# A held table in a fifth unit, layer 1's bias as a row of its weights, and transposes in pairs of banks, in a recommendation tower on one core

### Which function is being tuned?

```python
e = jnp.stack([tbl_0[ids[:, 0]], ..., tbl_25[ids[:, 25]]], axis=1)      # (2048, 26, 128)
combined = jnp.concatenate([e, r_dense_x[:, None, :]], axis=1)          # (2048, 27, 128)
interact = jnp.einsum('bfd,bgd->bfg', combined, combined)
z = interact[:, triu_i, triu_j]                                         # (2048, 351)
h = jnp.concatenate([z, r_dense_x], axis=1)
h = jnp.maximum(h @ W_top1 + b_top1, 0.0)                               # 479 -> 512
h = jnp.maximum(h @ W_top2 + b_top2, 0.0)                               # 512 -> 256
y = h @ W_top3                                                          # 256 -> 1
```

### Which lines change?

Four things change.

1. `EXTRA_UNITS` goes from (1, 3, 5, 7) to (1, 2, 4, 5, 7): five units multiply the added held table, not four. Such a unit has 20 matmuls and 3 one-hot pieces more, and 2 transposes and 2 indirect DMAs less.
2. The transposes of a unit's first half, one bank after each of the tables 0, 2, 4 and 6, come as two banks after table 3 and two after table 5. In the second half three banks come one after the other behind layer 1.
3. Layer 1's bias becomes a 118th row of the last chunk of its weights, with ones in `z_h` and zeros in `z_l`. ScalarE's Relu reads the bank directly, without a bias; VectorE's copy `h1_x = max(bank + bias, 0)` goes, and the low part is made in one operation, `max(bank, 0) - h1_h`. TensorE waits for a bank until the low part is made.
4. In the last unit VectorE makes the second half of `h2`, beside ScalarE.

```diff
         after = {o: [] for o in tables}
-        for w in range(NB):
-            after[2 * w] += [rows[w]]
-        after[5] += [("dense", 0)]
+        after[3] += rows[0:2]
+        after[5] += rows[2:4] + [("dense", 0)]
...
         if whole:
-            after[end - 1] += rows[NB:NB + 1] + l1[:1] + following[:1]
-            after[end] += l1[1:2] + following[1:2] + rows[NB + 1:NB + 2] + l1[2:] + rows[NB + 2:NB + 3]
+            after[end - 1] += l1[:1] + following[:1]
+            after[end] += l1[1:] + following[1:2] + rows[NB:NB + 3]
...
-                    terms = three(w1z_h[:, c - 1, n], w1z_l[:, c - 1, n], *(part[:, c - 1, :] for part in z_of(j)[1:]))
+                    rows = slice(0, z_rows[c - 1])
+                    terms = three(w1z_h[rows, c - 1, n], w1z_l[rows, c - 1, n],
+                                  *(part[rows, c - 1, :] for part in z_of(j)[1:]))
...
                 elif kind == "l1":
-                    pe.wait_ge(h1_high, j * N1 + k - 1)
+                    pe.wait_ge(h1_low, j * N1 + k - 1)
                 elif kind == "l2":
-                    pe.wait_ge(h1_high, j * N1 + 3 + k)
+                    pe.wait_ge(h1_low, j * N1 + 3 + k)
...
+            def bias_ones(j):
+                nc.scalar.copy(z_of(j)[1][96:ZR + 1, ZC - 1, :], ones[96:ZR + 1, :].to_broadcast([ZR + 1 - 96, UC])
+                               ).then_inc(bias_row, 1)
...
                 nc.scalar.copy(dense_of(i)[0][:], dense_cols()).then_inc(dense_high, 1)
+                if is_last(i):
+                    bias_ones(i)
...
                 elif kind == "l1":
-                    act.wait_ge(h1_full, j * N1 + k + 1)
-                    nc.scalar.activation(h1_h[:, k, :], bank_of(j, kind, k), ACT.Relu, bias=b1_sb[:, k:k + 1]
-                                         ).then_inc(h1_high, 1)
+                    act.wait_ge(l1_done, j * N1 + k + 1)
+                    nc.scalar.activation(h1_h[:, k, :], bank_of(j, kind, k), ACT.Relu).then_inc(h1_high, 1)
                 elif kind == "l2" and k == N2 - 1:
-                    for n in range(N2):
+                    for n in range(1 if is_last(j) else N2):
...
+            def bias_zeros(j):
+                dve.wait_ge(bias_row, 3 if is_last(j) else 1)
+                nc.vector.tensor_tensor(z_of(j)[2][96:ZR + 1, ZC - 1, :], ones[96:ZR + 1, :].to_broadcast([ZR + 1 - 96, UC]),
+                                        z_of(j)[1][96:ZR + 1, ZC - 1, :].bitcast(fp32), ALU.subtract).then_inc(bias_row, 1)
...
                 elif kind == "l1":
-                    dve.wait_ge(l1_done, j * N1 + k + 1)
-                    if k == 0:
-                        reached(dve, y_out, 16 * min(j, UNITS - 2))
-                    if k >= 2:
-                        dve.wait_ge(h1_low, j * N1 + k - 1)
-                    nc.vector.tensor_scalar(h1_x[:, k % 2, :], bank_of(j, kind, k), b1_sb[:, k:k + 1], 0.0, ALU.add, ALU.max
-                                            ).then_inc(h1_full, 1)
-                    if k >= 1:
-                        h1_lower(j, k - 1)
-                    if k == N1 - 1:
-                        h1_lower(j, k)
+                    dve.wait_ge(h1_high, j * N1 + k + 1)
+                    nc.vector.scalar_tensor_tensor(h1_l[:, k, :], bank_of(j, kind, k), 0.0, h1_h[:, k, :].bitcast(fp32),
+                                                   ALU.max, ALU.subtract).then_inc(h1_low, 1)
+                elif kind == "l2":
+                    dve.wait_ge(l2_done, j * N2 + k + 1)
+                    nc.vector.tensor_scalar(h2[:, k, :], bank_of(j, "l2", k), b2_sb[:, k:k + 1], 0.0, ALU.add, ALU.max
+                                            ).then_inc(h2_last, 1)
...
-EXTRA_UNITS = (1, 3, 5, 7)
+EXTRA_UNITS = (1, 2, 4, 5, 7)
```

More of the change, by code:

```diff
@@ L195, in dlrm_tower_kernel @@
         gram = sb("gram", [ROWS_UP, PAIR, F, GROUPS], fp32)
-        z_h = sb("z_h", [ZR, ZC, UC], f32r)
-        z_l = sb("z_l", [ZR, ZC, UC], f32r)
+        z_h = sb("z_h", [ZR + 1, ZC, UC], f32r)
+        z_l = sb("z_l", [ZR + 1, ZC, UC], f32r)
         h1_h = sb("h1_h", [128, N1, UC], f32r)
@@ L223, in dlrm_tower_kernel @@
         late_at = placed_at["hot"]
-        for name, shape, dt in (("z_raw", [ZR, ZC, UC], fp32), ("z_h", [ZR, ZC, UC], f32r), ("z_l", [ZR, ZC, UC], f32r),
+        for name, shape, dt in (("z_raw", [ZR, ZC, UC], fp32), ("z_h", [ZR + 1, ZC, UC], f32r), ("z_l", [ZR + 1, ZC, UC], f32r),
                                 ("den_h", [128, S, GROUPS], f32r), ("den_l", [128, S, GROUPS], f32r),
@@ L237, in dlrm_tower_kernel @@
         den_l = sb("den_l", [128, S, GROUPS], f32r)
-        w1z_h = sb("w1z_h", [ZR, ZC, H1], f32r)
-        w1z_raw, w1z_l = raw_and_low("w1z_l", [ZR, ZC, H1])
+        w1z_h = sb("w1z_h", [ZR + 1, ZC, H1], f32r)
+        w1z_raw, w1z_l = raw_and_low("w1z_l", [ZR + 1, ZC, H1])
         w1d_h = sb("w1d_h", [128, H1], f32r)
@@ L245, in dlrm_tower_kernel @@
         ones = sb("ones", [128, 1], fp32)
-        b1_sb = sb("b1_sb", [128, N1], fp32)
         b2_sb = sb("b2_sb", [128, N2], fp32)
-        weight_parts = [tuple(w[:, c, :] for w in (w1z_raw, w1z_h, w1z_l)) for c in range(ZC)]
+        z_rows = [ZR + (c == ZC - 1) for c in range(ZC)]
+        weight_parts = [tuple(w[0:z_rows[c], c, :] for w in (w1z_raw, w1z_h, w1z_l)) for c in range(ZC)]
         weight_parts += [tuple(w[:] for w in (w1d_raw, w1d_h, w1d_l))]
@@ L299, in dlrm_tower_kernel @@
         l1_done = sem("l1_done")
-        h1_full = sem("h1_full")
+        bias_row = sem("bias_row")
         h1_high = sem("h1_high")
@@ L304, in dlrm_tower_kernel @@
         h2_made = sem("h2_made")
+        h2_last = sem("h2_last")
         first_weighed = sem("first_weighed")
@@ L388, in weights @@
                 for c in range(ZC):
-                    sp.dma_start(w1z_raw[:, c, :], w1[c * ZR:(c + 1) * ZR, :]).then_inc(weights_in, 16)
+                    sp.dma_start(w1z_raw[0:ZR, c, :], w1[c * ZR:(c + 1) * ZR, :]).then_inc(weights_in, 16)
+                sp.dma_start(w1z_raw[ZR:ZR + 1, ZC - 1, :], b1[:, :]).then_inc(weights_in, 16)
                 sp.dma_start(w1d_raw[:], w1[PAIRS:PAIRS + D, :]).then_inc(weights_in, 16)
@@ L392, in weights @@
                 sp.dma_start(w3_sb[:], w3[:, :]).then_inc(small_in, 16)
-                sp.dma_start(b1_sb[:], b1[:, :]).then_inc(small_in, 16)
                 sp.dma_start(b2_sb[:], b2[:, :]).then_inc(small_in, 16)
@@ L575, in later @@
                         pe.wait_ge(w_split, NW)
+                        pe.wait_ge(bias_row, 2)
                     for c in range(ZC + 1):
@@ L594, in later @@
                     for c in range(N2):
-                        pe.wait_ge(h2_made, j * N2 + c + 1)
+                        if c == 0:
+                            pe.wait_ge(h2_made, j * N2 + 1)
+                        else:
+                            pe.wait_ge(h2_last, 1)
                         ins = nc.tensor.matmul(o[0:1, :], w3_sb[:, c:c + 1], h2[:, c, :], start=c == 0, stop=c == N2 - 1)
@@ L616, in _ @@
             unit(0)
-            pe.wait_ge(small_in, 48)
+            pe.wait_ge(small_in, 32)
             for i in range(1, UNITS):
@@ L653, in weights_high @@
                 if n == 0:
-                    act.wait_ge(weights_in, 16 * (ZC + 2))
+                    act.wait_ge(weights_in, 16 * (ZC + 3))
                 raw, high, _ = weight_parts[n]
@@ L688, in later @@
                     raw, high, _ = z_of(j)
-                    nc.scalar.copy(high[:, k, :], raw[:, k, :]).then_inc(z_high, 1)
+                    nc.scalar.copy(high[0:ZR, k, :], raw[:, k, :]).then_inc(z_high, 1)
                 elif kind == "l1":
-                    act.wait_ge(h1_full, j * N1 + k + 1)
-                    nc.scalar.activation(h1_h[:, k, :], bank_of(j, kind, k), ACT.Relu, bias=b1_sb[:, k:k + 1]
-                                         ).then_inc(h1_high, 1)
+                    act.wait_ge(l1_done, j * N1 + k + 1)
+                    nc.scalar.activation(h1_h[:, k, :], bank_of(j, kind, k), ACT.Relu).then_inc(h1_high, 1)
                 elif kind == "l2" and k == N2 - 1:
-                    for n in range(N2):
+                    for n in range(1 if is_last(j) else N2):
                         act.wait_ge(l2_done, j * N2 + n + 1)
@@ L725, in _ @@
             nc.scalar.copy(h1_x[:, 1, 0:1], ones[:])
+            bias_ones(0)
             for o in range(3):
@@ L730, in _ @@
             unit(0)
-            act.wait_ge(small_in, 48)
+            act.wait_ge(small_in, 32)
             for i in range(1, UNITS):
@@ L786, in dense_part @@
                 dve.wait_ge(dense_high, i + 1)
+                if i == 0 or is_last(i):
+                    bias_zeros(i)
                 high, low = dense_of(i)
@@ L793, in weigh @@
                 to = weigh_of(j)
+                if j < UNITS - 2:
+                    reached(dve, y_out, 16 * j)
                 nc.vector.tensor_scalar(to[:, 0, :], h2[:, 0, :], w3_sb[:, 0:1], None, ALU.mult
@@ L798, in weigh @@
```

(25 more changed lines are left out.)

### What does the profiler show before the change?

The page is one execution under the profiler, slowest core; times in us unless marked ns, Lnnn a source line. Parts: engine busy times, 40 slices in busy tenths (PEclk is TensorE's granted clock), DMA queues, the critical chain, the costliest instruction groups (busy, mean ns, idle before and its releaser), DMA issues.

```text
span 353.3 us, 9973 instructions
## 1 busy us (share of the span) xinstructions
PE 329.5 (93%) x4250; PEld 318.5 (90%) x4250; DVE 261.5 (74%) x312; ACT 157.1 (44%) x287; POOL 240.6 (68%) x255
## 2 busy tenths in 40 slices
PE   0878789999999999999999999999999999998996
PEld 0877679999999999999999999999999999988984
DVE  4999988984699647994499656995499746991234
ACT  4669752335424363335424353334524353335323
POOL 5777777777777777777777777777777777771000
PEclk9989999999999999999999999999999999999999
DMA  7999525642356325461256325462256424420310
GB/s 208 381 340 328 133 68 164 170 116 56 80 156 187 98 69 142 110 186 50 70 158 196 103 65 143 96 205 53 70 149 165 138 71 123 105 61 18 91 42 2
DMA packets 32987, 45.60 MB, mean 129 GB/s; under 512 B 18887, under 2 KB 21071, under 8 KB 32942
## 3 DMA queue, kind: packets, MB, share of 16 engines
q1 hardware_dynamic: 24088, 27.13, 26.3%
q0 software_dynamic: 7936, 16.27, 16.9%
q10 hardware_dynamic: 918, 1.56, 1.4%
HBM read 38.73 MB, written 6.20 MB: 127 GB/s over the span
## 4 chain that ended last, share of the span: by engine, by line
PE 79%; POOL 11%; issue 4%; DMA 2%; ACT 1%; DVE 1%; ACTq 1%; DVEq 0%; POOLq 0%
PE ps_feat L516 20%; PE ps_feat L517 20%; PE ps_gram L533 14%; PE ps_mix L551 11%; POOL emb L467 11%; PE ps_feat L493 7%; PE ps_mix L585 4%; PE ps_mix L590 1%; DMA emb<-in_tbl,idx 1%; PE ps_mix L600 1%; DMA idx<-in_ids 1%; PE ps_feat L551 1%; ACTq L381 1%; ACT feat L667 0%; ACT h L697 0%
## 5 line engine op out<-in xcount | busy, mean ns | idle before, releaser
L467 POOL DMA_INDIRECT emb<-in_tbl,idx x248 | 239.9, 967 | 77.8 <-issue 74.4
L780 DVE TENSOR_TENSOR hot<-ids_row,ps_rows 128x1024 fp32r<-128x1024 int32 (+1 forms) x172 | 196.8, 1199 | 10.5 <-PE ps_feat L517 6.7
L516 PE MATMUL ps_feat<-hot,held_h 128*128 128x256 f32 x640 | 162.3, 293 | 14.1 <-DVE held_l L758 10.2
L517 PE MATMUL ps_feat<-hot,held_l 128*128 128x256 f32 x640 | 157.8, 285 | 0.0
L516 PEld LDWEIGHTS ps_feat<-hot,held_h 128*128 128x128 f32 x640 | 124.1, 194 | 17.9 <-issue 15.0
L517 PEld LDWEIGHTS ps_feat<-hot,held_l 128*128 128x128 f32 x640 | 124.4, 194 | 0.0
L667 ACT COPY feat<-ps_feat 128x512 f32<-128x512 f32 (+2 forms) x108 | 65.2, 615 | 115.1 <-PE ps_feat L517 60.6
L533 PEld LDWEIGHTS ps_gram<-feat 128*56 128x56 f32 x2048 | 54.8, 132 | 3.7 <-ACT feat L667 1.5
L533 PE MATMUL ps_gram<-feat 128*56 128x56 f32 x2048 | 57.0, 216 | 1.1 <-ACT feat L667 1.1
L493 PE MATMUL ps_feat<-ident,emb 128*128 128x128 f32 x248 | 38.0, 277 | 4.4 <-DMA emb<-in_tbl,idx 4.3
L680 ACT COPY gram<-ps_gram 120x432 f32<-120x432 f32 x64 | 33.3, 520 | 19.6 <-PE ps_gram L533 18.7
(11 more groups left out here) (113 smaller groups left out, 291.4 us busy)
## 6 DMA issues: line engine op xcount, KB each, us to landing
ids_row<-in_ids_h SPq DMA_DIRECT2D x40, 256.0 KB, 4.4
products_dram<-gram SPq DMA_DIRECT2D x30, 189.0 KB
held_raw<-in_held SPq DMA_DIRECT2D x8, 512.0 KB, 10.9
emb<-in_tbl,idx POOLq DMA_INDIRECT x248, 2.6
z_raw<-products_dram SPq DMA_DIRECT2D x84, 26.0 KB
held_raw<-in_held ACTq DMA_DIRECT2D x2, 512.0 KB, 4.8
dense<-in_dense_t SPq DMA_DIRECT2D x8, 128.0 KB
w1z_raw<-in_W_top SPq DMA_DIRECT2D x3, 234.0 KB
```

What stands on the lines that cost most here:

```text
L467: pool.indirect_dma_start(emb[:, h, f, :], None, table, bass.IndirectOffsetOnAxis(ap=idx[:, i * UNIT + h, f:f + 1].bitcast(u32), axis=0),) ...
L516: nc.tensor.matmul(dst, high[:, first + c, :], moving, start=q == 0 and c == 0, stop=False)
L517: ins = nc.tensor.matmul(dst, low[:, first + c, :], moving, start=False, stop=ends)
L780: nc.vector.tensor_tensor(hot[:, n % HOTS, 0:count, :], bass.AP(ids_row, o * UC, [[SLOTS * UC, HR], [0, count], [1, UC]]), row_nums[:, num ...
```

### How fast was the old version?

| what | value |
|---|---|
| median of 3 executions | 355.77 us (354.15 to 355.91) |
| the profiled execution: time, span | 355.19 us, 353.3 us |
| TensorE matmul (PE) busy | 329.5 us, 93% of the span |
| VectorE (DVE) busy | 261.5 us, 74% |
| GpSimd (POOL) busy | 240.6 us, 68%, in 248 indirect DMAs |
| ScalarE (ACT) busy | 157.1 us, 44% |
| chain that ended last | PE 79%, POOL 11%, issue 4%, DMA 2% |

### Faster or slower?

The kernel now needs 0.82% more time.

The changed kernel takes 358.02 us (median of 5 executions, 357.64 to 358.32) against 355.77 us in the same series (median of 5, 354.15 to 356.33): ratio 1.0082, 95% interval 1.0064 to 1.0100, slower by 2.3 us.

A forecast was written before the change was run, and what follows sets the result against it. TensorE was taken to bound the kernel from 57 to about 315 us. Terms 2.2 + 1.3 - 0.3 - 0.7 + 0.3 - 1.3 - 0.5 gave +1.0 us, so 356.8 us, range 354.0 to 359.3 us.

The forecast's parts named there:

- The likeliest case: Whole kernel: no change, within half a per cent, chance 0.52, against 0.17 for faster and 0.31 for slower.
- The table: Fifth unit's added table on TensorE: 20 matmuls, 2.4 us, less two transposes of 0.11 us each, net +2.2 us.
- VectorE's lighter load: Where TensorE bounds the kernel: VectorE's and GpSimd's relief is off the path, so no saving there.
- The failed step: Transposes in pairs of banks: they save nothing on TensorE; the sum has no term for them outside unit 1.
- Unit 1: Fourth bank, moved forward: TensorE waits for its last fetch until about 68 us, +1.3 us, less a 0.3 us wait.
- a second step that failed: Unit 7's added table: its 0.7 us wait for a feature bank goes, as the new order frees it earlier, -0.7 us.
- the wait ahead of the last products: At the end: this 1.1 us wait grows by the bias row's copy on ScalarE, about +0.3 us.
- The end: Last layer 1: low part of third block about 2.1 us after, not 3.4, -1.3 us; unit 6 and shared h2 -0.5 us.

### Why the sum fell short and the range held

Forecast were 356.8 us, no change beyond half a per cent; measured were 358.02 us, slower by 0.82%. The range of 354.0 to 359.3 us held it, but the sum fell short. Between the two profiled executions, 3.1 us apart, it missed 2.1 us: 1.5 in the middle units, which it put at nothing beyond the table, 0.9 in unit 7 and 0.3 at the end, less 0.4 in unit 1 and 0.15 at the table. The likeliest case, a change within half a per cent, did not come.

**The main cause.** The slowdown is the added table in a fifth unit and the new order of the transposes, about 2 us each, less 1.8 us that the bias row of layer 1 and the shared `h2` (VectorE makes one half in the last unit) give back. With the table back in four units the kernel took 356.07 us; with the old places of the transposes 356.15 us; with both undone 353.86 us, against 358.02 us for the whole change and 355.6 us for the kernel before. TensorE is busy 93% of the span, so whatever it does or waits for more in a unit lengthens the run.

**The table was priced rightly.** It was put at 20 matmuls of 0.12 us less two transposes of 0.11 us, 2.2 us. A unit with it lasts 2.05 us longer than one without, and taking it back gave 1.95 us. GpSimd's two fetches less did not give the cost back, and VectorE's lighter load shortened no unit in the middle (39.21 us with and without it, in the old order), as foreseen.

**The failed step: two banks of transposes in a row were put at nothing.** The forecast said that pairs save TensorE nothing, and had no cost for them in the sum. The matmul time was indeed unchanged, 0.11 us a transpose. What was left out is who frees the next bank. Three feature banks form a ring, and each table or group of transposes takes the bank that was used three back. With one bank of transposes at a time, at least a whole table (1.9 us) lay between the closing of a bank and its next use; behind a pair the next bank is the one closed just ahead of the pair. ScalarE's copy of it takes 0.64 us and can start only when the last table is through TensorE; the pair covers 0.79 us with eight transposes, 0.68 us with seven, and the next matmul came 0.90 us after the start of the pair with either. That eight and seven took the same showed that something else set the time. With ScalarE copying only 16 of the 256 samples from these banks (0.19 us a copy, TensorE's work unchanged), the two times became 0.79 and 0.68 us, and the kernel took 356.84 us, 1.2 us less than the changed one.

A unit with the added table has one pair of each kind, 0.33 us, and that is its growth (0.3 us). A unit without it has two pairs of eight, 0.22 us, and grew by 0.34 us in unit 6. What the pairs leave over there (about 0.1 us) is in layer 1, which the new order starts ahead of the fifth bank of transposes and no longer behind it: its first use of the second chunk of products came 0.28 us after the matmul before, where it was 0.19 us, and the weight loads' waits have a line that they did not have before, once in unit 3 and once in unit 6:

```profile
PEld ps_mix L553 <- DVE z_l L825: 0.4, 2, 0.2
```

With the short copy this wait grew to 0.26 us and unit 6 gained nothing (39.52 us), while the units with the table fell from 41.58 to 41.24 us. In all, five units grew by 0.3 us each, 1.5 us, most of it from the pairs. With unit 1's 0.9 us (below) the new order comes to 2.4 us in the traces, where putting it back took 1.9 us off the median; intervals of 0.2% on either side allow for that.

A copy in two halves, the first feature while TensorE fills the other half of the bank, would not help as the copy is laid out here: a copy of one feature alone took 0.64 us, as long as that of both. It would also put two engines in one bank at once. The Trainium skill, "PSUM — Partial Sum Buffer", section "PSUM bank collisions raise a hardware error", says that this is an error and not a stall; no run here shows it, and it wasn't tried.

**Why the list of waits didn't show it.** It names no wait of TensorE for ScalarE in units 2 to 6. A matmul is drawn 0.28 us long while the next one starts 0.12 us after it, so a stall of 0.11 us lies under the matmul before. The stall of 0.22 us does too: the seven transposes are drawn 0.93 us long, and the next matmul starts after 0.90. The Trainium skill, "Perfetto Trace Analysis", section "Tensor Engine Instruction (MATMUL, LD_WEIGHTS)", says that TensorE's end times are estimated; that agrees with these rows. Starts, and the length of a unit from mark to mark, do show it. So does, in part, the list of the weight loads' waits, which has this line for the changed kernel:

```profile
PEld ps_feat L516 <- ACT feat L673: 1.3, 5, 0.5
```

With the copy of 16 samples only the longest of the five is left, in unit 0; the four that went, 0.2 us each, lie in units 2, 4, 5 and 7, the ones whose second pair has seven transposes. The stalls of 0.11 us behind eight are in neither list.

**Unit 1 was foreseen.** The fourth bank of transposes was said to come before its fetch had landed, for a net cost of 1.0 us. TensorE waited 1.6 us there, until 67.01 us (forecast were about 2.1 us, until 68), and unit 1 ended 0.9 us later on the means of four traces each, 0.57 us by the profiled executions of the kernel before and the changed one. With the old order in unit 1 alone the kernel took 356.95 us, 1.1 us less.

**Unit 7 was misjudged, by a second step that failed.** The wait of its added table was to go (-0.7 us), since the new order would free its feature bank earlier, and the wait ahead of the last products was to grow a little (+0.3 us), -0.4 us together. Unit 7 grew by 0.46 us up to those products. The first wait was never one for a bank, though the profile names ScalarE's copy as its end. By the order of the steps the added table takes the bank of tables 6 and 7, whose copy was over at 312.9 us, 3.9 us before the wait ended. What ended shortly before it was VectorE's first one-hot piece for that table (before, then after):

```profile
315.52 1.21 DVE L780 TENSOR_TENSOR hot<-ids_row,ps_rows 128x1024 fp32r<-128x1024 int32 x1
316.88 0.36 PE L516 MATMUL ps_feat<-hot,often_h 128*128 128x256 f32 x1 [0.68 <-ACT feat L667]
...
319.55 1.21 DVE L792 TENSOR_TENSOR hot<-ids_row,ps_rows 128x1024 fp32r<-128x1024 int32 x1
320.90 0.35 PE L516 MATMUL ps_feat<-hot,often_h 128*128 128x256 f32 x1 [0.34 <-DVE hot L792]
```

The matmul follows the end of the piece by 0.15 and by 0.14 us, and by as much in the traces with the old order, with four units and with the short copy. The wait shrank by 0.34 us because the two pairs of unit 7 held TensorE up for 0.33 us; with the short copy it is 0.68 us again. So the pairs cost unit 7 nothing on balance, and the 0.7 us could not be had by freeing the bank earlier. The wait ahead of the products grew from 1.11 to 1.66 us, because the copy that writes 22 rows of ones takes 0.40 us ahead of the copies that the products need.

**The end went nearly as forecast.** One VectorE operation for the low part in place of two, and the shared h2, were said to save 1.8 us. From the last products on the span is 1.5 us shorter. In the last layer 1 the low parts now keep up: behind its last matmul TensorE goes on to the next layer with no wait, and from the first of the two small matmuls between those layers (L606, L600 before) to the first matmul of L593 (L590 before) it is 2.7 us where it was 3.9. The chain of waits there:

```profile
349.13 0.36 PE ps_gram L553 x3
349.49 0.52 PE ps_mix L606 x2
350.01 1.26 PE ps_gram L588 x9
351.26 1.05 PE ps_mix L588 x9
352.32 0.36 PE ps_gram L593 x3
```

The bias row and the shared `h2` alone gave 1.8 us (0.9944 of the time before, interval 0.9918 to 0.9969). Part of that may be TensorE's clock. Of the 30 executions of the kernel before in that series, 8 had a mean granted clock of 0.995 and took 356.65 us on the mean, and the other 22 had 0.999 or 1.000 and took 355.24 us; all ten with the bias row and the shared `h2` had 0.999 or 1.000. Against the 22 the gain is 1.4 us. In the profiled execution before, the granted clock was 0.50 (1.2 GHz) from 21 to 24 us, after TensorE had been idle from 18.4 to 20.8 us. In the profiled executions they gave 0.6 us only, 352.7 against 353.3 us. The profiled execution with them had a wait of 0.96 us for a low part that the other traces have at 0.4 us or less. What makes it come and go was not looked into.

**What stays open.** The second half's new order (three banks in a row behind layer 1) was not run alone. Its twelve transposes take 1.41 us to the products, where a bank of four takes 0.53; at 0.11 us for each of the eight more that is no extra cost. How much layer 1's earlier start costs apart from the pairs was not run alone either.

### What carries over to other kernels?

When steps are regrouped on the busiest engine, count buffers as well as instructions: find the buffer that the step behind the group will take, and who frees it how long after the group starts. In this ring of three, single banks of transposes between the tables cost nothing, while two in a row left the copy only their own time. Read such stalls from starts, and from one unit's length against the same unit of before, not from a list of waits alone. Where the profile names who ended a wait, check it against the program: which bank does this step take, and when did its copy end? And a test that shortens a suspected cost must show in its trace that the cost really became shorter.

### What did the runs show of the hardware?

The time of ScalarE's copy from a feature bank to `feat` is not in proportion to its elements. Per partition, 512 of them (two features for 256 samples, side by side) took 0.64 us, 256 (one feature for the same 256 samples, each written alone) 0.64 us too, and 32 (two features for 16 samples) 0.19 us. From the banks of transposes, 512 (four features for 128 samples) took 0.58 to 0.62 us and 384 (three features for 128 samples) 0.50 us. So a copy of one feature costs as much as one of two, while fewer samples make it shorter. Whether that lies in the isolated 4-byte writes or in the way the source is read, no run here tells.
